# A graph attention kernel's end part: order of the last products, and extra transposes of the identity on TensorE

**Trace summary.** One profiled execution on the slowest core, in us unless ns is written; L12 is line 12 of the kernel. 1 busy time (PEld: TensorE's weight loads), 2 busy tenths in 40 slices (PEclk: granted clock), 3 DMA queues, 4 the chain that ended last, 5 costly groups with the idle time before them and its releaser, 6 DMA issues. The chain is left out here.

```text
span 847.6 us, 25356 instructions
## 1 busy us (share of the span) xinstructions
PE 819.3 (97%) x6984; PEld 677.7 (80%) x6984; DVE 740.3 (87%) x2371; ACT 716.8 (85%) x1717; POOL 636.2 (75%) x860
## 2 busy tenths in 40 slices
PE   7899999999999999999999999999999999999976
PEld 5577888787888888788887888888788888878655
DVE  5878898989989898998989989898998989899945
ACT  4898988979888898988989898898989889898933
POOL 3647687777878878787887878788787978878863
PEclk9999999999999999999999999999999999999998
DMA  7314242332414243342423324243332423333101
GB/s 227 96 44 101 63 101 83 89 97 78 102 60 113 68 108 81 93 102 62 112 74 102 84 90 102 68 106 80 96 90 84 102 74 100 86 90 95 41 1 50
DMA packets 60895, 74.13 MB, mean 87 GB/s; under 512 B 15936, under 2 KB 33984, under 8 KB 60864
## 3 DMA queue, kind: packets, MB, share of 16 engines
q1 hardware_dynamic: 55904, 68.73, 30.3%
q10 hardware_dynamic: 4704, 4.49, 2.0%
q0 software_dynamic: 256, 0.52, 0.3%
HBM read 14.94 MB, written 8.42 MB: 28 GB/s over the span
## 5 line engine op out<-in xcount | busy, mean ns | idle before, releaser
L1235 POOL TENSOR_SCALAR probs<-probs,rden 128x512 f32<-128x512 f32 x512 | 349.4, 697 | 132.1 <-DVE rden L910 129.8
L686 ACT ACTIVATE probs<-probs,row_min 128x512 f32<-128x512 f32 x512 | 371.6, 727 | 25.2 <-DVE row_min L904 24.8
L904 DVE CUSTOM_DVE_ANT_0 probs<-s_bank,mask 128x512 f32<-128x512 f32 x512 | 335.5, 684 | 40.1 <-PE s_bank L385 33.8
L392 PE MATMUL pt_bank<-ident,probs 128*128 128x128 f32 x2048 | 271.8, 274 | 6.0 <-ACT pt L693 2.2
L392 PEld LDWEIGHTS pt_bank<-ident,probs 128*128 128x128 f32 x2048 | 236.0, 141 | 37.6 <-issue 12.8
L385 PE MATMUL s_bank<-k_stack,q_stack 96*128 96x512 f32 x512 | 196.4, 443 | 4.8 <-DVE row_min L904 2.4
L693 ACT COPY pt<-pt_bank 128x512 f32<-128x512 f32 x256 | 148.9, 582 | 41.4 <-PE pt_bank L392 39.8
L408 PE MATMUL o_bank<-pt,v_cur 128*32 128x256 f32 x2048 | 123.8, 382 | 0.1
L385 PEld LDWEIGHTS s_bank<-k_stack,q_stack 96*128 96x128 f32 x512 | 90.5, 189 | 39.0 <-issue 17.9
L686 ACT ACTIVATION_READ_ACCUMULATOR probs<-probs,row_min 128x1 f32 x512 | 100.0, 195 | 0.0
L408 PEld LDWEIGHTS o_bank<-pt,v_cur 128*32 128x32 f32 x2048 | 60.2, 109 | 43.6 <-issue 10.8
(11 more groups left out here) (120 smaller groups left out, 1336.4 us busy)
## 6 DMA issues: line engine op xcount, KB each, us to landing
q_stack<-q_hi SPq DMA_DIRECT2D x252, 64.0 KB, 2.0
k_stack<-k_hi SPq DMA_DIRECT2D x248, 64.0 KB, 2.0
x_in<-in_x_dram SPq DMA_DIRECT2D x16, 512.0 KB, 3.5
q_stack<-q_lo SPq DMA_DIRECT2D x128, 64.0 KB, 2.0
k_stack<-k_lo SPq DMA_DIRECT2D x124, 64.0 KB, 2.0
out_dram<-z SPq DMA_DIRECT2D x15, 512.0 KB, 3.0
shift_rows<-shift_scratch ACTq DMA_DIRECT2D x15, 256.0 KB, 3.5
probs<-in_adj_dram SPq DMA_DIRECT2D x1, 1024.0 KB, 7.6
```

The costliest lines, as they stand in the source:

```text
L392: mm = nc.tensor.transpose(pt_bank[:, s, kt, :], probs[:, u % RING, s, kt * P:(kt + 1) * P], ident[:, :])
L686: nc.scalar.activation(p, p, ACT.Exp, bias=row_min[:, u % RING, s:s + 1], scale=-1.0, accum_out=den[:, u % RING, s:s + 1]).then_inc(exp_do ...
L904: nc.vector.tensor_tensor_reduce(probs[:, u % RING, s, :], s_bank[:, s, :], mask0[:, 2 * place(u)[1] + s, :], 1.0, TOP, ALU.add, ALU.min, ...
L1235: nc.gpsimd.tensor_scalar(p, p, rden[:, u % RING, s:s + 1], 1.0, ALU.mult, ALU.mult).then_inc(normed, 1)
```

**Old kernel.**

- time, median of 3 runs: 851.48 us (851.26 to 851.74)
- profiled execution, its own time: 849.52 us
- its span: 847.6 us
- TensorE matmul busy: 819.3 us (97%)
- VectorE busy: 740.3 us (87%)
- ScalarE busy: 716.8 us (85%)
- GpSimd busy: 636.2 us (75%)

**Reference program.**

```python
# x: (16, 512, 256) f32, adj: (512, 512) int32
def attention(h, adj, Wq, bq, Wk, bk, Wv, bv, Wo, bo):      # layer 0, 8 heads of 32
    q, k, v = (split_heads(h @ W.T + b) for W, b in ((Wq, bq), (Wk, bk), (Wv, bv)))
    scores = where(adj == 0, -inf, einsum('bhqd,bhkd->bhqk', q, k) / sqrt(32))
    out = einsum('bhqk,bhkd->bhqd', softmax(scores), v)
    return merge_heads(out) @ Wo.T + bo

def gat(X, A, W, a):                                        # layer 1
    h = X @ W                                               # (16, 512, 128)
    e = leaky_relu(h @ a[0] + swapaxes(h @ a[1], 1, 2), 0.2) + -1e9 * (1 - A)
    return concatenate([softmax(e) @ h, h], axis=-1)

x = layernorm(x + attention(x, adj, ...))
x = layernorm(x + gat(x, adj, W, a))
```

**Patch.** On TensorE the first half of the older batch's product, `pv1(0, m1)`, is put ahead of the output projection, and the second half stays behind it. On VectorE the statistics of the older batch's first half come behind both of its outputs, so that the residual of the last batch stands right behind `left_output(c - 1, 0, m1)`. TensorE gets 8 transposes of the identity behind each turning of x and 6 behind each layer 1 projection, with no reader of what they write. The 24 that were there stay.

```diff
+            def keep_clock(n):
+                for i in range(n):
+                    nc.tensor.transpose(o_bank[:, 0:P], ident[:, :], ident[:, :])
+
             def last_layer1(c):                      # TensorE

                 pv(U // G - 1, c)
+                wait(pe, p1_done, 4 * c)
+                wait(pe, v_new_done, 2 * c + 2)
+                pv1(0, m1)
                 wait(pe, ot_lo_done, 4 * c + 4)
                 wait(pe, y_done, 2 * c + 1)
                 out_projection(1, 0)
                 out_projection(1, 1)
-                wait(pe, p1_done, 4 * c)
-                wait(pe, v_new_done, 2 * c + 2)
-                pv1(0, m1)
                 pv1(1, m2)
                 for half, bank in ((0, m1), (1, m2)):
                     wait(pe, x1_done, 4 * c + 2 * half + 2)
                     wait(pe, z_left_done, 4 * c - 2 + 2 * half)
                     x1_transposed(half, bank)
+                    keep_clock(8)
                     wait(pe, x1t_copied, 2 * c + half + 1)
...
                     mm.then_inc(h_done, 1)
+                    keep_clock(6)
...
                 wait(pe, y_done, 2 * c + 2)
-                for i in range(24):
-                    nc.tensor.transpose(o_bank[:, 0:P], ident[:, :], ident[:, :])
+                keep_clock(24)
...
                 ot_low(c, U // G - 1)                # VectorE
                 left_output(c - 1, 0, m1)
-                left_stats(c - 1, 0)
-                left_moments(c - 1, 0)
                 residual(c, 1)
                 row_stats(c, 1)
                 row_moments(c, 1)
                 left_output(c - 1, 1, m2)
+                left_stats(c - 1, 0)
+                left_moments(c - 1, 0)
                 left_stats(c - 1, 1)
                 left_moments(c - 1, 1)
                 last_edge(c, 0)
```

**Estimate beforehand.** The end part was taken as one chain of waits through all engines, so time off it comes off the kernel: 2.1 + 0.5 + 0.96 + 0.9 - 0.6 = 3.9, taken as 3.6 us; predicted 847.9 us, range 847.1 to 849.7.

**Outcome.** Run time went down by 0.61%.

| | before | after |
|---|---|---|
| time, median (all runs of this comparison) | 851.61 us (851.26 to 852.16, 4 runs) | 846.01 us (845.28 to 847.60, 4 runs) |
| ratio, with its 95% interval | | 0.9939 (0.9923 to 0.9955) |
| profiled execution, its own time | 849.52 us | 846.73 us |
| its span | 847.6 us | 844.9 us |

A forecast was written before the change was run, and what follows sets the result against it.

The forecast's parts named there:

- the residual of the last batch about 3.0 us earlier: VectorE's second residual, at 820.41 before, starts at once when the projection ends near 817.4, about 3.0 us earlier.
- only 2.1 of those 3 us reach the second turning of x: TensorE reaches the second turning later than x is ready (near 821.9): near 822.7 instead of 824.86, 2.1 us earlier.
- the clock: Behind the second turning, the granted clock is 1.00 instead of 0.50, as TensorE is nearly without idle time.
- The turning: Turning of x on TensorE, 1.12 us long, loses some 0.5 us at the full clock.
- the projection: Layer 1 projection behind the second turning goes from 2.15 to 1.19 us at the full clock, 0.96 in the sum.
- The neighbour transposes: TensorE's neighbour transposes lose about 0.9 us at the full clock.
- the added transposes: They outlast the copies that they hide behind by 0.3 us each time, costing 0.6 us in all.
- the 0.3 us held back for ScalarE: Gain taken as 3.6 instead of 3.9 us, as ScalarE's first edge copy must be in before VectorE goes on.
- what stands behind the first edge step was taken as unchanged: The forecast's sum has no term for work behind VectorE's first edge step.
- The feared other side: The clock falls all the same: added transposes take twice their time, about 2.5 us more, no clock gain; about 851.3 us.

The follow-up runs named there:

- a second trace with the same code up to there: Kernel before, with GpSimd's sum in the end part cut to 8 of the 128 right columns of each tile; one run, 849.07 us.
- the second trace: Changed kernel run again without an edit, beside the kernel before: 847.69 us against 850.33 us, ratio 0.9966 (0.9946 to 0.9985).

**Why the prediction was wrong.**

The prediction had the kernel faster, at 847.9 us, by 3.6 us. Measured were 846.01 against 851.61 us, ratio 0.9939 (0.9923 to 0.9955), below its range. The direction was right, and so was the mechanism for the residual and for the clock, but the sum was too small: the second turning of x came 0.9 us earlier than it had, and the work behind VectorE's edge steps, for which it had no term, became 0.6 us shorter.

**Main cause of the gain.** It is the order of the work, on TensorE above all: the older batch's first product half fills the time in which TensorE waited for the attention output, and the residual of the last batch, which stood behind the older batch's first output and its statistics until 6.6 us into the end part (from the end of the last product with V to the end of the span), now waits for the projection alone. With the two orders alone, and none of the 28 added transposes, the end part took 28.80 us, against 33.83 before and 28.55 with the whole change, and the kernel 847.56 against 852.51 us, ratio 0.9953 (0.9934 to 0.9971). With the transposes alone and both old orders the end part took 33.89 us and the kernel 851.02 against 852.51 us, ratio 0.9982 (0.9963 to 1.0001).

**Step that held: the residual of the last batch about 3.0 us earlier.** It starts 3.52 us behind the last product with V instead of 6.64: 3.1 us.

**Term that was mis-sized: only 2.1 of those 3 us reach the second turning of x** (the transposes of the second half of x for layer 1). The prediction added up busy times, 1.19 us for a projection and 127 ns for each added transpose, and had TensorE come late to a half of x that was ready. The busy times of such groups are longer than the distance of their starts: from start to start 8 transposes took 0.87 us, 109 ns each, and the projection 0.99. The 127 ns came from 24 transposes that took 3.05 us, which began in a stretch with a mean granted clock of 0.72; with the clock at 1.00 the same 24 took 2.78. From the first turning to the second it was 2.96 us, and the second turning came 3.0 us earlier (8.06 against 11.09 us). That is 0.9 us of the error.

**Term that came out near its size, in part by luck: the clock.** The prediction had 1.5 us for it, after the cost of the added transposes; from the second turning to VectorE's first edge step (its first addition of the neighbour term) the time fell from 5.99 to 4.38 us, 1.6 us. Before, the granted clock in that stretch was 0.50, which is 1.2 GHz, and fell after TensorE had idled 1.90 us; after, it was 1.00, which is 2.4 GHz. But it stayed at 1.00 with the orders alone too, where that idle time was 0.41 us. The Trainium skill, page "TensorE: Matmul & The Clock Gate", section "What's actually happening", has half rate as the default and activity as what releases it; the traces agree, in that the clock fell after the 1.90 us of idling and stayed up after the 0.41 us. But not all the terms inside held. The turning gave 0.5 us and the projection 1.0, as predicted. The neighbour transposes, with 0.9 predicted, gave next to nothing on the path: from the start of the copy of h to ScalarE's first edge step it was 1.16 us before, 1.10 after and 0.91 with the orders alone. Against that, the added transposes cost 0.2 us instead of 0.6 at the edge step (12.44 us into the end part, 12.27 with the orders alone), and the 0.3 us held back for ScalarE was not lost. The size of the term is also uncertain by the state of the clock: in a second trace with the same code up to there the old stretch took 5.48 us instead of 5.99.

**Step that was missing: what stands behind the first edge step was taken as unchanged.** It fell from 16.75 to 16.11 us, 0.6 us. Before, VectorE's first masking (its step with the inputs `edge` and `mask`) met GpSimd's sum for the right half of the last output and took 1.39 us, after it took 0.68. With that sum cut to 8 of 128 columns in the kernel before, the masking took 0.68 us and the stretch 16.07 us. The Trainium skill, page "SBUF — State Buffer", section "Who interferes with whom", says that a VectorE instruction with two SBUF inputs contends with a GpSimd instruction that reads SBUF, and that the issue order decides who blocks. The traces agree on the contention: the masking reads two arrays of SBUF and the sum too, while the edge step, which reads one of its arrays from PSUM, took 0.75 us beside the sum as without it. On the order they agree where the starts lie 0.07 us or more apart; at 0.01 and 0.02 us the recorded starts do not show who was first.

Together: 3.03 + 1.61 + 0.64 = 5.28 us in the end part, where the prediction had 2.1 + 1.5 + 0 = 3.6. Each of these terms is a difference between single traces.

**The feared other side** was that the clock falls all the same. It did not in either trace of the changed kernel, up to TensorE's last matmul. With VectorE's old order put back alone it did, though later: the second turning came only 0.6 us later, but GpSimd's sum started 0.08 us ahead of the second masking, the masking took 1.64 us, TensorE idled for 1.57 us, and the mean clock of the two stretches behind it was 0.59 and 0.56. The end came 2.9 us later. In the changed kernel the sum starts 0.01 us ahead of the second masking (0.02 in the second trace), and the masking goes through in 0.68 us. The prediction's price for this case does not add up from its own terms: 2.1 us won and 2.5 lost would give about 851.9 us, not 851.3.

**What stays open.** The medians differ by 5.6 us in one comparison and by 2.6 in the other (847.69 against 850.33, ratio 0.9966, 0.9946 to 0.9985), while the end part of the changed kernel was 28.55 and 28.50 us. The part that no edit touches ended between 813.8 and 817.7 us in eight traces, and that scatter is nearly as large as the effect. It is not spread evenly: the four traces with TensorE's old order ended it at 813.8 to 815.1 us, the four with its new order at 815.4 to 817.7. Whether that is chance or comes with the changed kernel no run here tells; if it does come with it, the kernel gains less than its end part. How often the masking loses against the sum in the timed executions was not seen. Whether the added transposes are worth anything in a timed median isn't settled: the traces give 28.80 us without them against 28.55 and 28.50, and this 0.3 us does not stand at the clock. Without them the first output of the last batch waited 1.10 us for GpSimd's sum, which had itself waited 4.91 us for the store of the older batch's output, instead of 3.10.

**What to carry to other kernels.**

Fill TensorE's wait with work that has to be done anyhow, ahead of the result that everything waits for, before adding work without a use: that freed the chain and kept the clock up at once (5.0 of 5.3 us), while in the trace of the transposes alone 1.6 us were gained and given back. Price a string of matmuls by the distance of their starts, not by the sum of their busy times. Where VectorE and GpSimd both read two arrays from SBUF at about the same time, look at which comes first: here the masking was held up where the sum started 0.07 or 0.08 us ahead of it and went through where that was 0.01 or 0.02, and this decided over about 1 us directly and, with TensorE's idle time and clock, over about 2.2 us in all.

**What the runs showed of the hardware that was not expected.**

The same program does not start at the same speed every time. In the second trace of the changed kernel some of the first projections took 0.63 us a matmul instead of 0.39. The cause is not shown: the granted clock reads 1.00 in both traces from 8 to 16 us. The two traces have the following (timelines, the first trace first):

```profile
9.57 0.39 PE L359 MATMUL m<-xt_lo,qkv_hi 128*128 128x512 f32 x1
...
36.66 0.38 SPq L332 DMA_DIRECT2D x_in<-in_x_dram  x1
```

```profile
10.60 0.63 PE L359 MATMUL m<-xt_lo,qkv_hi 128*128 128x512 f32 x1
...
39.36 0.39 SPq L332 DMA_DIRECT2D x_in<-in_x_dram  x1
```

The load of the next input is 2.7 us later in the second. At the end of the last product with V 1.35 us of that are left (817.70 against 816.35), a quarter of what the end part gains; a gain of this size is read from the stretch that the change touches, beside the medians.

Gaps of TensorE that do not differ much in length had very different prices within one run. With the added transposes and the old orders, 1.25 us without work ahead of the second turning left the clock at 1.00, while 1.59 us ahead of the second turning of the probabilities, not long after another wait of 0.69 us, was followed by a clock of 0.50. Whether the length of the gap or the work around it made the difference is not shown.
